# Which of a table's three row pieces ScalarE rounds, in an embedding-bag kernel

**Profiler page.** How to read it: one execution, slowest core, us unless ns; L and a number is a source line. 1 busy time by engine, 2 the same in 40 slices (tenths; PEclk the granted TensorE clock), 3 DMA queues, 4 the chain that set the end, 5 groups by cost and what they waited for, 6 DMA issues and landing times.

```text
span 665.8 us, 15516 instructions; the slowest of 8 cores (654.7 to 665.8 us)
## 1 busy us (share of the span) xinstructions
PE 591.4 (89%) x5936; PEld 487.0 (73%) x5936; DVE 597.2 (90%) x376; ACT 587.2 (88%) x445; POOL 528.1 (79%) x303
## 2 busy tenths in 40 slices
PE   1879788899899899999999998998999999989987
PEld 1658667687687786886777876876867877867866
DVE  8899868999999998999998999999989999999933
ACT  3898779999989998999989999999989999999950
POOL 8899997988777988988877888888888898898110
PEclk9979879999999998999999999999999999999989
DMA  7175777687778697687779687777768877877720
GB/s 215 32 181 149 188 165 184 184 222 206 189 175 217 169 243 178 166 230 204 192 185 235 179 205 191 208 206 183 226 165 204 227 178 194 223 189 183 214 71 14
DMA packets 65305, 122.66 MB, mean 184 GB/s; under 512 B 33063, under 2 KB 34961, under 8 KB 65234
## 3 DMA queue, kind: packets, MB, share of 16 engines
q1 hardware_dynamic: 29778, 85.70, 43.0%
q0 software_dynamic: 33648, 34.28, 26.2%
q10 hardware_dynamic: 1808, 1.71, 0.9%
HBM read 94.04 MB, written 0.00 MB: 141 GB/s over the span
## 4 chain that ended last, share of the span: by engine, by line
PE 49%; DVE 18%; issue 13%; ACT 8%; POOL 6%; DMA 5%; DVEq 0%; POOLq 0%; ACTq 0%
PE acc L493 19%; PE slots L471 12%; PE acc L498 11%; DVE hot_high L695 10%; ACT counts L649 7%; PE hidden L540 6%; DVE hot_low L695 4%; POOL bag_part L434 4%; DMA bag_part<-tables,bag_idx_sb 3%; DVE planes L725 2%; DMA hot_low<-hot_low 2%; POOL hot_low L443 1%; DVE planes L738 1%; PE turned L525 1%; DVE low L685 1%
## 5 line engine op out<-in xcount | busy, mean ns | idle before, releaser
L649 ACT ACTIVATE counts<-slots 128x1568 fp32r<-128x1568 uint8 x384 | 542.6, 1495 | 52.4 <-PE slots L471 51.8
L434 POOL DMA_INDIRECT bag_part<-tables,bag_idx_sb x200 | 460.9, 2305 | 54.4 <-issue 51.3
L493 PE MATMUL acc<-counts,planes 128*128 128x256 f32 x2030 | 317.6, 298 | 8.6 <-DVE planes L738 6.5
L493 PEld LDWEIGHTS acc<-counts,planes 128*128 128x128 f32 x2030 | 264.6, 192 | 13.1 <-issue 13.0
L471 PE MATMUL slots<-hot_low,hot_high 115*128 115x98 bf16 x3072 | 212.6, 212 | 60.8 <-ACT counts L649 31.5
L471 PEld LDWEIGHTS slots<-hot_low,hot_high 115*128 115x128 bf16 x3072 | 160.7, 99 | 129.6 <-issue 118.5
L695 DVE TENSOR_TENSOR hot_high<-iota,high 114x4096 f16<-114x4096 uint16 x96 | 219.3, 2285 | 0.0
L695 DVE TENSOR_TENSOR hot_low<-iota,low 114x3136 f16<-114x3136 uint16 x96 | 172.0, 1793 | 27.3 <-PE slots L471 26.6
L738 DVE TENSOR_TENSOR planes<-raw,planes 128x1792 fp32r<-128x1792 f32 (+1 forms) x73 | 147.0, 2013 | 17.7 <-ACT planes L619 12.7
L443 POOL DMA_DIRECT2D hot_low<-hot_low x88 | 82.2, 934 | 43.2 <-DVE hot_low L695 41.6
L498 PE MATMUL acc<-counts,raw 128*64 128x256 f32 x644 | 90.5, 391 | 0.0
(11 more groups left out here) (37 smaller groups left out, 53.8 us busy)
## 6 DMA issues: line engine op xcount, KB each, us to landing
raw<-tables SPq DMA_DIRECT2D x168, 448.0 KB, 5.5
hot_low<-hot_low POOLq DMA_DIRECT2D x88, 306.2 KB
w<-ow_counted SPq DMA_DIRECT2D x24, 256.0 KB
bag_part<-tables,bag_idx_sb POOLq DMA_INDIRECT x200, 5.9
idx<-pair_idx SPq DMA_DIRECT2D x12, 114.0 KB
raw<-dw_t ACTq DMA_DIRECT2D x1, 1024.0 KB, 8.2
w<-dense_t ACTq DMA_DIRECT2D x1, 512.0 KB, 4.0
w<-ow_gathered SPq DMA_DIRECT2D x4, 128.0 KB
```

What stands on the lines that cost most here:

```text
L434: pool.indirect_dma_start(bag_part[:, i, j * D:(j + 1) * D], None, all_rows, bass.IndirectOffsetOnAxis(ap=bag_idx[:, n:n + 1], axis=0), co ...
L493: mm = pe.matmul(acc[:, 0:NB], planes[:, split % RING, first + r, :, :].rearrange("p s d -> p (s d)").bitcast(F32R), counted_row(t, a, r). ...
L649: act.activation(stored(t, k).bitcast(F32R).rearrange("p a r (i s) -> p a r i s", s=2), src, ACT.Copy) \
```

**Old kernel.**

| | before |
|---|---|
| median of 3 runs | 665.8 us (663.03 to 666.1) |
| profiled execution, its own time | 667.62 us |
| span of its slowest core (core 3) | 665.8 us |
| TensorE matmul busy | 591.4 us (89%) |
| VectorE busy | 597.2 us (90%) |
| ScalarE busy | 587.2 us (88%) |
| L649, ScalarE copies counts out of a slot | x384, 1495 ns each |
| L619, ScalarE rounds a piece | x25, 1684 ns each |
| L725, VectorE rounds a piece | x48, 1094 ns each |
| L738, VectorE subtracts | x73, 2013 ns each |
| idle of TensorE before L471, ended by ScalarE's counts | 31.5 us |
| idle of TensorE before L471, ended by VectorE's high one-hots | 7.8 us |
| idle of TensorE before L493, ended by VectorE's subtraction | 6.5 us |

**Reference program.**

```python
dense_x = _mlp(dense_features, d_w1, d_b1, d_w2, d_b2)
pooled = jax.vmap(lambda tbl, idx: jnp.take(tbl, idx, axis=0).sum(axis=1))(emb_tables, sparse_features)
B = dense_features.shape[0]
emb_x = jnp.transpose(pooled, (1, 0, 2)).reshape(B, -1)
features = jnp.concatenate([dense_x, emb_x], axis=1)
logits = _mlp(features, o_w1, o_b1, o_w2, o_b2)
```

**Change tried.** The tuple of the pieces that VectorE rounds goes from the second and third to the first and third. ScalarE rounds the remaining one, the second. In the last table the single short fourth piece has the place of a first one, so VectorE now rounds it too. The subtractions all stay on VectorE, and the order in which pieces are taken stays.

```diff
-DVE_ROUNDED = (1, 2)
+DVE_ROUNDED = (0, 2)
```

**After the run.** New time over old: 1.0632, so slower.

The changed kernel takes 708.59 us (median of 4 runs, 704.86 to 709.59) against 665.95 us before: 42.6 us slower, ratio 1.0632 with a 95% interval of 1.0574 to 1.069.

A forecast was written before the change was run, and what follows sets the result against it. The prediction took TensorE, ScalarE and VectorE, each 88 to 90% busy, to bound the kernel in turn. It summed 665.8 - 2 (VectorE's gain) + 2 (disturbed bounds) + 1 (last table) = 667 us, range 661 to 675 us.

The forecast's parts named there:

- The sum of ScalarE's and VectorE's terms: At TensorE's step T+12: VectorE wins 0.3 to 0.4 us, only about 0.1 us a table usable; -2 us over 23 tables.
- a second bound: At TensorE's step T+12: ScalarE's ten counts end at 326.4 instead of about 325.4, beside VectorE's hold until 326.61.
- VectorE win 2 us in all: VectorE's earlier second subtraction shortens the stretch before TensorE's hold; about 0.1 us a table usable, -2 us over 23 tables.
- VectorE's wait for ScalarE before the second subtraction: VectorE's subtraction for the second piece must wait for ScalarE's rounding until 312.5, against 312.95 before.
- the allowance for what disturbs the two bounds: ScalarE and VectorE bounds within 0.2 us, each disturbed by DMA, clock and gathered parts: some 0.1 us a table, +2 us.
- The way to slower that it named: ScalarE's lag holds TensorE 0.4 us a table, giving 675 us; slower by over 0.5% was given 0.34.

**Why the prediction was wrong.**

**The main cause of the measured outcome.** The kernel went from 665.95 to 708.59 us because GpSimd falls behind with its gathers of rows for the two gathered tables, and so issues too late a transfer that TensorE needs in every round (it turns one-hots from float16 to bfloat16). VectorE now waits 0.8 us in every table for ScalarE to round the second piece, just before it subtracts. That shifts VectorE's instructions against GpSimd's. A gather ends about 1.45 us after the VectorE instruction it began in, so gathers that began near the end of an instruction now meet more of one, or nearly a whole one: two in a row that took 1.8 and 1.9 us in the kernel before take 3.3 and 2.5 us. GpSimd no longer makes good the lag that most rounds with three gathers give it; on the slowest core it issues the transfer up to 8 us late. TensorE waits 37.3 us for it instead of 6.4 us, and its clock is at half for 58 us instead of 25 us, which costs some 8 us more (an estimate: of 17.9 us more busy time, 9.5 us also come with most gathers left out, where the change costs nothing). Three measurements show the cause. With nine tenths of the gathers left out, the changed kernel takes 657.5 us and the kernel before 658.9 us. With ScalarE rounding the second piece four steps earlier, so that VectorE doesn't wait, the changed kernel takes 670.2 us. With that kernel, and a wait of 0.7 us in the mean put back before VectorE's second subtraction, it takes 704.4 us, though nothing on ScalarE was changed. A fourth measurement fits them: with the gathers of the changed kernel given out evenly over the rounds, the transfer is never issued more than 3.3 us late, and the kernel takes 683.9 us, 28.3 us of which are one wait at the start, behind the gathers that were moved there.

**The sum of ScalarE's and VectorE's terms held.** The prediction had ScalarE become a second bound just where VectorE held TensorE before, and it had VectorE win 2 us in all. TensorE's wait for ScalarE grew by 6.4 us and its waits for VectorE fell by 11.3 us; with most gathers out, where GpSimd has time to spare, the two kernels can't be told apart (658.9 and 657.5 us, intervals that overlap). The prediction even had VectorE's wait for ScalarE before the second subtraction, at 0.75 us (from 311.75 to 312.5 in its working; 0.81 us in the trace after).

**The step that failed** is the allowance for what disturbs the two bounds, DMA, clock and the gathered parts: "cost some 0.1 us a table, +2 us". The change costs 42.6 us with all gathers and gains 1.4 us without most of them, so this term came to about 44 us, or 1.9 us in each of 23 tables. The prediction counted three engines and took GpSimd for a mere disturbance. But GpSimd stood on the page of the kernel before with 528.1 us (79%) busy, and TensorE waits for a transfer that it issues in every round. The wait of VectorE was counted for VectorE alone, where it costs nothing, and not for the engine whose gathers are timed by VectorE's instructions.

**The way to slower that it named** (ScalarE's lag holds TensorE 0.4 us a table, 675 us) wasn't the one. ScalarE's lag did cost about that much, 6.4 us or 0.3 us a table, but with most gathers left out, where it grew as much (30.8 to 37.3 us), VectorE gave it back and the time didn't rise. The range of 661 to 675 us had no room for a fourth engine.

**What stays open.** The changed kernel with the early rounding is still 0.7% slower than the kernel before, and TensorE still waits 17 to 24 us for GpSimd's transfer. VectorE now rounds the first piece at a place where, in the kernel before, it was idle for about 0.8 us before the next one-hots. By the traces that is a likely reason: after a round with three gathers the transfer is issued 6.2, 5.0, 3.5 us late in this kernel, and 5.3, 3.3, 0.9 us late in the kernel before. But it wasn't run by itself, and neither was VectorE's wait in the kernel before; that the wait would cost as much without VectorE rounding the first piece isn't shown. Why a late transfer can also take longer to land (8.2 us in one case, 5.5 us in the median) wasn't tried either.

**What to carry to other kernels.**

Before a small wait is called free, look at every engine whose work is timed by the one that waits, and not only at the engines at 90%: here a wait of 0.7 to 0.8 us a table on VectorE, which costs VectorE nothing, moved 34 to 38 us through GpSimd. Where GpSimd issues both gathers and a transfer that the main path needs, look at the lag between "input ready" and "issued" over many rounds; a kernel in which it soon returns to its floor and one in which it doesn't may differ by no more than one instruction of VectorE that comes 0.6 us later. What the side work costs in all shows when it is taken out (here nine tenths of it: 7 us for the kernel before, 51 us for the changed one).

**What the runs showed of the hardware that was not expected.**

- A gather issued by GpSimd mostly lasts until about 1.45 us after the end of the VectorE instruction in which it began, be that a one-hot comparison, a subtraction or a rounding (medians of 1.41 to 1.47 us in the changed kernel's slowest core); with VectorE idle it takes 1.55 to 1.60 us. So most took between 1.6 and 3.6 us.
- A lag of GpSimd can keep itself up. In the changed kernel's slowest core it was under 1.5 us in 35 of 82 rounds and above 5 us in 37. Once at 6 us it didn't shrink, although the mean load of GpSimd is only 78%. Each of the five waits of TensorE of 4.3 to 5.0 us was followed by 6.9 to 7.6 us in which VectorE stood idle, waiting for TensorE, and GpSimd caught up; the lag was then back at 0.6 us.
- The clock fell to half during waits of 4 to 5 us on TensorE: 14 products took 2.74 us after such a wait and 1.94 us later. The cores spent 7 to 25 us each at half clock before and 35 to 58 us after.
